# Experts with tokens on the PSUM partitions in the second product, the gate as a scalar per partition

**Profiler page.** The page is one execution under the profiler, slowest core; times in us unless marked ns, Lnnn a source line. Parts: engine busy times, 40 slices in busy tenths (PEclk is TensorE's granted clock), DMA queues, the critical chain, the costliest instruction groups (busy, mean ns, idle before and its releaser), DMA issues. The chain is left out here.

```text
span 714.9 us, 14189 instructions
## 1 busy us (share of the span) xinstructions
PE 618.3 (86%) x5298; PEld 437.6 (61%) x5298; DVE 443.2 (62%) x1237; ACT 379.6 (53%) x842; POOL 134.6 (19%) x193
## 2 busy tenths in 40 slices
PE   4675778789998999989998999899998999789696
PEld 2452556457765677657765776576756686456464
DVE  5555568566756776587667674777558656643401
ACT  3342447246755566556655665456645575355363
POOL 4031231111112021112112202201111202112112
PEclk9556779879999999999999999999999999899899
DMA  6501512110002010211011100201021000000000
GB/s 190 168 15 56 166 43 77 53 45 24 10 22 67 18 30 6 63 38 31 2 52 53 31 1 17 74 16 31 3 67 38 31 2 0 8 1 1 9 0 8
DMA packets 35943, 27.99 MB, mean 39 GB/s; under 512 B 3801, under 2 KB 32481, under 8 KB 35874
## 3 DMA queue, kind: packets, MB, share of 16 engines
q1 hardware_dynamic: 35154, 25.65, 11.9%
q10 hardware_dynamic: 720, 1.44, 0.7%
HBM read 19.73 MB, written 7.34 MB: 38 GB/s over the span
## 5 line engine op out<-in xcount | busy, mean ns | idle before, releaser
L1676 ACT ACTIVATE hh<-pZ,cols 128x256 f32<-128x256 f32 x235 | 111.6, 475 | 99.7 <-PE pZ L1590 98.8
L1618 PE MATMUL pY<-hh,w2e 128*128 128x256 f32 x480 | 148.8, 395 | 0.2 <-DVE ym L1734 0.2
L1771 POOL TENSOR_TENSOR acc<-acc,ym 128x256 f32<-128x256 f32 x64 | 46.7, 729 | 292.4 <-DVE ym L1734 292.4
L1618 PEld LDWEIGHTS pY<-hh,w2e 128*128 128x128 f32 x480 | 74.1, 191 | 11.0 <-issue 2.8
L1588 PE MATMUL pZ<-x6h,w1e 128*128 128x256 f16 x235 | 65.4, 278 | 11.2 <-ACT hh L1676 7.3
L1117 ACT ACTIVATE pr<-sx 128x512 f32<-128x512 f32 x96 | 60.4, 630 | 23.5 <-DVE sx L1271 23.2
L1590 PE MATMUL pZ<-x6h,w1e 128*128 128x256 f16 x235 | 64.3, 274 | 0.0
L1589 PE MATMUL pZ<-x6h,w1e 128*128 128x256 f16 x235 | 64.3, 274 | 0.0
L1519 POOL TENSOR_TENSOR rstd<-ve,half 128x2 f32<-128x2 f32 x40 | 28.2, 706 | 190.7 <-DVE ve L1326 190.6
L873 PEld LDWEIGHTS pG<-vb,pt 128*64 128x64 f32 x1536 | 58.0, 145 | 9.9 <-issue 8.8
L873 PE MATMUL pG<-vb,pt 128*64 128x18 f32 x1536 | 61.9, 216 | 0.1
(11 more groups left out here) (241 smaller groups left out, 1228.4 us busy)
## 6 DMA issues: line engine op xcount, KB each, us to landing
k_scratch<-kh SPq DMA_DIRECT2D x48, 128.0 KB, 1.8
ks<-k_scratch SPq DMA_DIRECT2D x96, 64.0 KB, 2.0
sx<-in_x SPq DMA_DIRECT2D x16, 128.0 KB, 2.9
stage<-in_w1e SPq DMA_DIRECT2D x8, 256.0 KB, 3.3
w2e<-in_w2e SPq DMA_DIRECT2D x8, 256.0 KB, 3.9
xT<-in_xT SPq DMA_DIRECT2D x8, 128.0 KB, 2.3
cT<-in_cT SPq DMA_DIRECT2D x8, 128.0 KB, 2.5
x<-in_x SPq DMA_DIRECT2D x8, 128.0 KB, 2.2
```

The source lines that it names most:

```text
L1618: nc.tensor.matmul(down_bank(k, J, e), k.w2e[:, cols], k.hh[:, e % 2, j, :], start=(j == 0), stop=(j == EB - 1)).then_inc(k.down_b, 1)
L1676: nc.scalar.activation(k.hh[:, e % 2, j, :], up_bank(k, J, n), ACT.Relu, bias=k.cols[:, B1COL + b:B1COL + b + 1]).then_inc(k.up_read, 1)
L1771: Q.tensor_tensor(k.acc[:], k.acc[:], k.ym[:, e % 2, :], ALU.add).then_inc(k.acc_done, 1)
```

**Old kernel.**

- time, median of 3 runs: 719.42 us (717.49 to 725.72)
- the profiled execution: 716.67 us, its span 714.9 us
- mean granted TensorE clock: 0.929
- PE busy: 618.3 us (86%)
- PEld busy: 437.6 us (61%)
- DVE busy: 443.2 us (62%)
- ACT busy: 379.6 us (53%)
- POOL busy: 134.6 us (19%)

**Task.**

```python
gates = softmax(x @ Wg + bg)                                  # 8 experts, per token
hmid = relu(einsum('bsh,ehd->bsed', x, W1) + b1)              # 128 -> 512 per expert
eout = einsum('bsed,edh->bseh', hmid, W2) + b2                # 512 -> 128 per expert
y = einsum('bse,bseh->bsh', gates, eout)
return x + y                                                  # then the layer norm
```

**Modification.** The second product swaps its operands: for each 128 tokens of the job the relu's block `hh` is the weight operand and W2's block moves, so the bank gets tokens on the partitions and output features along them. The gate is then `g[:, t, e]`, one scalar per partition, and VectorE does `xr += bank * gate` in one operation per 128 tokens, straight into the residual. The b2 product is turned in the same way and is added to `xr` first. The fifth unit of each expert, its operands `sel` and `gTh`, the copies to `gB`, `ym`, `acc` and GpSimd's sums, and the transposes at the end are gone. The planned times, which set the merged order on each engine, are new in all tables (START and UNIT are shown; STRETCH, EXPERTS_AFTER, WHEN and NUDGE differ too). The setup loses the load and the cast of `sel`, and two staging views of the convolution's taps that lay in `gB` and `ym` get a tile `taps` of their own.

```diff
@@ -29,8 +29,7 @@
 NB = P // S
 STEPS = 2 * TS
 EB = ED // P
-UNITS = EXPERTS * (EB + 1)
-BLOCKS = EXPERTS * EB
+UNITS = EXPERTS * EB
 LAG = 3
 HB = HIDDEN // P
...
-START = [12.6, 82.225, 149.3, 216.55, 284.95, 353.35, 424.9, 492.525]
+START = [19.0, 88.225, 155.7, 223.35, 291.8, 362.125, 433.525, 500.175]
-UNIT = [1.391, 1.31, 1.313, 1.103, 1.445, 1.298, 1.244, 1.123]
+UNIT = [1.7688, 1.5175, 1.6862, 1.5018, 1.8273, 1.4695, 1.432, 1.5238]
...
@@ -1547,16 +1537,12 @@
 
 def unit(n):
 
-    return n // (EB + 1), n % (EB + 1)
+    return n // EB, n % EB
 
 
 def up_at(J, n, after=0.0):
 
     return J.then(GATES + after, n)
-
-
-def is_block(n):
-    return 0 <= n < UNITS and n % (EB + 1) < EB
 
 
@@ -1591,32 +1577,25 @@
 
     def up(n):
 
+        if n >= up_banks(J):
+            pe.wait_ge(k.up_read, UNITS * J.n + n - up_banks(J) + 1)
+        cols = slice(n * P, (n + 1) * P)
+        mm3(up_bank(k, J, n), (k.w1e[:, 0, cols], k.w1e[:, 1, cols]), (toks(k.x6h[:, 0], s), toks(k.x6h[:, 1], s)),
+            True, True).then_inc(k.up_done, 1)
+
+    def down(n):
+
         e, j = unit(n)
-        first = UNITS * J.n + n
-        if n == 0:
-            pe.wait_ge(k.gT_lo, J.n + 1)
-        if n >= up_banks(J):
-            pe.wait_ge(k.up_read, first - up_banks(J) + 1)
-        bank = up_bank(k, J, n)
-        if j == EB:
-            nc.tensor.matmul(bank, k.sel[:, e, :], k.gTh[:], start=True, stop=True).then_inc(k.up_done, 1)
-        else:
-            cols = slice((EB * e + j) * P, (EB * e + j + 1) * P)
-            mm3(bank, (k.w1e[:, 0, cols], k.w1e[:, 1, cols]), (toks(k.x6h[:, 0], s), toks(k.x6h[:, 1], s)), True, True
-                ).then_inc(k.up_done, 1)
-
-    def down(n):
-
-        e, j = unit(n)
-        b = EB * e + j
         pe.wait_ge(k.up_read, UNITS * J.n + n + 1)
         if n == 0:
             pe.wait_ge(k.acc_init, J.n + 1)
         if j == 0 and e > tail(J):
-            pe.wait_ge(k.y_scaled, EXPERTS * J.n + e - tail(J))
-        cols = slice((EB * e + j) * P, (EB * e + j + 1) * P)
-        nc.tensor.matmul(down_bank(k, J, e), k.w2e[:, cols], k.hh[:, e % 2, j, :], start=(j == 0), stop=(j == EB - 1)
-                         ).then_inc(k.down_b, 1)
+            pe.wait_ge(k.y_added, TS * (EXPERTS * J.n + e - tail(J)))
+        for t in range(TS):
+            last = nc.tensor.matmul(tiles(down_bank(k, J, e))[:, t, :], k.hh[:, e % 2, j, t * P:(t + 1) * P],
+                                    k.w2e[:, n * P:(n + 1) * P], start=(j == 0 and t == 0), stop=(j == EB - 1),
+                                    skip_group_check=True)
+        last.then_inc(k.down_b, 1)
 
     yield J.then(0.2)
...
@@ -1641,39 +1620,30 @@
     yield J.then(3.6)
     pe.wait_ge(k.gT_f32, J.n + 1)
     if J.n:
-        pe.wait_ge(k.m_v, 5 * J.n - 4)
-    nc.tensor.matmul(down_bank(k, J), k.b2[:], k.gT[:], start=True, stop=True).then_inc(k.b2_filled, 1)
+        pe.wait_ge(k.y_added, TS * EXPERTS * J.n)
+    for t in range(TS):
+        last = nc.tensor.matmul(tiles(down_bank(k, J))[:, t, :], k.gT[:, t * P:(t + 1) * P], k.b2[:],
+                                start=True, stop=True)
+    last.then_inc(k.b2_filled, 1)
     for n in range(UNITS + LAG):
         if n < UNITS:
             yield up_at(J, n)
             up(n)
-        if is_block(n - LAG):
+        if n >= LAG:
             yield up_at(J, n, 0.4)
             down(n - LAG)
-    yield up_at(J, UNITS + LAG, 2.5)
-    pe.wait_ge(k.acc_done, EXPERTS * (J.n + 1))
-    for t in range(TS):
-        last = nc.tensor.transpose(down_bank(k, J)[:, t * P:(t + 1) * P], k.acc[:, t * P:(t + 1) * P], ident)
-    last.then_inc(k.y_T, 1)
 
 
 def experts_scalar(nc, act, k, J):
 
-    def gate(n):
-        e, _ = unit(n)
-        act.wait_ge(k.up_done, UNITS * J.n + n + 1)
-        if EXPERTS * J.n + e > 1:
-            act.wait_ge(k.y_scaled, EXPERTS * J.n + e - 1)
-        nc.scalar.copy(k.gB[:, e % 2, :], up_bank(k, J, n)).then_inc(k.up_read, 1)
-
     def hidden(n):
 
         e, j = unit(n)
-        b = EB * e + j
-        act.wait_ge(k.up_done, UNITS * J.n + n + 1)
-        if BLOCKS * J.n + b >= 2 * EB:
-            act.wait_ge(k.down_b, BLOCKS * J.n + b - 2 * EB + 1)
-        nc.scalar.activation(k.hh[:, e % 2, j, :], up_bank(k, J, n), ACT.Relu, bias=k.cols[:, B1COL + b:B1COL + b + 1]
+        first = UNITS * J.n
+        act.wait_ge(k.up_done, first + n + 1)
+        if first + n >= 2 * EB:
+            act.wait_ge(k.down_b, first + n - 2 * EB + 1)
+        nc.scalar.activation(k.hh[:, e % 2, j, :], up_bank(k, J, n), ACT.Relu, bias=k.cols[:, B1COL + n:B1COL + n + 1]
                              ).then_inc(k.up_read, 1)
 
     yield J.then(1.4)
@@ -1683,13 +1653,9 @@
     yield J.then(3.2)
     act.wait_ge(k.gT_made, J.n + 1)
     nc.scalar.copy(k.gT[:], k.pZ[0:EXPERTS, 0:ST]).then_inc(k.gT_f32, 1)
-    nc.scalar.copy(k.gTh[0:EXPERTS, :], k.pZ[0:EXPERTS, 0:ST]).then_inc(k.gT_hi, 1)
     for n in range(UNITS):
         yield up_at(J, n, 0.5)
-        if is_block(n):
-            hidden(n)
-        else:
-            gate(n)
+        hidden(n)
 
 
 def experts_vector(nc, dve, k, J):
@@ -1715,38 +1681,36 @@
     V.reciprocal(k.gm[:, 2, :], k.gm[:, 1, :]).then_inc(k.gate_v, 1)
     yield J.then(2.4)
     dve.wait_ge(k.gate_v, first + 5)
+    if J.n:
+        dve.wait_ge(k.y_added, TS * EXPERTS * J.n)
     V.tensor_tensor(k.g[:], k.ge[:], k.gm[:, 2, :, None].to_broadcast([P, TS, EXPERTS]), ALU.mult
                     ).then_inc(k.gate_v, 1)
-    yield J.then(3.5)
-    dve.wait_ge(k.gT_hi, J.n + 1)
-    V.tensor_tensor(k.gTh[32:32 + EXPERTS, :], k.pZ[0:EXPERTS, 0:ST], k.gTh[0:EXPERTS, :], ALU.subtract
-                    ).then_inc(k.gT_lo, 1)
+    xr = k.xr[:, own(J.s)]
     yield J.then(3.9)
     dve.wait_ge(k.b2_filled, J.n + 1)
-    V.tensor_copy(k.acc[:], down_bank(k, J)).then_inc(k.acc_init, 1)
+    dve.wait_ge(k.xr_done, J.n + 1)
+    V.tensor_tensor(flat(xr), down_bank(k, J), flat(xr), ALU.add).then_inc(k.acc_init, 1)
     for e in range(EXPERTS):
-        yield up_at(J, (EB + 1) * e + EB - 1 + LAG, 1.1)
+        yield up_at(J, EB * e + EB - 1 + LAG, 1.1)
         ge = EXPERTS * J.n + e
         dve.wait_ge(k.down_b, EB * (ge + 1))
-        dve.wait_ge(k.up_read, UNITS * J.n + (EB + 1) * (e + 1))
-        if ge > 1:
-            dve.wait_ge(k.acc_done, ge - 1)
-        V.tensor_tensor(k.ym[:, e % 2, :], down_bank(k, J, e), k.gB[:, e % 2, :], ALU.mult).then_inc(k.y_scaled, 1)
-    yield up_at(J, UNITS + LAG, 3.0)
-    first = 5 * J.n
-    xr = k.xr[:, own(J.s)]
-    dve.wait_ge(k.y_T, J.n + 1)
-    dve.wait_ge(k.xr_done, J.n + 1)
-    V.tensor_tensor(flat(xr), down_bank(k, J), flat(xr), ALU.add).then_inc(k.m_v, 1)
-    yield up_at(J, UNITS + LAG, 3.5)
-    dve.wait_ge(k.m_v, first + 1)
+        if e:
+            dve.wait_ge(k.y_added, TS * ge)
+        else:
+            dve.wait_ge(k.acc_init, J.n + 1)
+        for t in range(TS):
+            V.scalar_tensor_tensor(xr[:, t, :], tiles(down_bank(k, J, e))[:, t, :], k.g[:, t, e:e + 1], xr[:, t, :],
+                                   ALU.mult, ALU.add).then_inc(k.y_added, 1)
+    yield up_at(J, UNITS + LAG, 1.8)
+    first = 4 * J.n
+    dve.wait_ge(k.y_added, TS * EXPERTS * (J.n + 1))
     for t in range(TS):
         V.bn_stats(k.m_st[:, t, :], xr[:, t, :]).then_inc(k.m_v, 1)
-    yield up_at(J, UNITS + LAG, 4.0)
+    yield up_at(J, UNITS + LAG, 2.3)
     for t in range(TS):
-        dve.wait_ge(k.m_v, first + t + 2)
+        dve.wait_ge(k.m_v, first + t + 1)
         V.bn_aggr(k.m_mv[:, t, :], k.m_st[:, t, :]).then_inc(k.m_v, 1)
-    yield up_at(J, UNITS + LAG, 6.0)
+    yield up_at(J, UNITS + LAG, 4.3)
     dve.wait_ge(k.m_ln_rstd, J.n + 1)
     for t in range(TS):
         V.tensor_scalar(xr[:, t, :], xr[:, t, :], k.m_mv[:, t, 0:1], k.m_rstd[:, t:t + 1],
@@ -1762,15 +1726,8 @@
     if J.c:
         pool.wait_ge(k.out_done[s], 16 * J.c)
     Q.tensor_tensor(k.xr[:, own(s)], k.x5[:, own(s)], k.x6[:, own(s)], ALU.add).then_inc(k.xr_done, 1)
-    for e in range(EXPERTS):
-        yield up_at(J, (EB + 1) * e + EB - 1 + LAG, 1.6)
-        ge = EXPERTS * J.n + e
-        pool.wait_ge(k.y_scaled, ge + 1)
-        if ge:
-            pool.wait_ge(k.acc_done, ge)
-        Q.tensor_tensor(k.acc[:], k.acc[:], k.ym[:, e % 2, :], ALU.add).then_inc(k.acc_done, 1)
-    yield up_at(J, UNITS + LAG, 4.5)
-    pool.wait_ge(k.m_v, 5 * J.n + 5)
+    yield up_at(J, UNITS + LAG, 2.8)
+    pool.wait_ge(k.m_v, 4 * J.n + 4)
     Q.tensor_scalar(k.m_ve[:, 0:TS], k.m_mv[:, 0:TS, 1], EPS, None, ALU.add).then_inc(k.m_ln_pool, 1)
     pool.wait_ge(k.m_ln_pool, J.n + 1)
     Q.tensor_tensor(k.m_rstd[:, 0:TS], k.m_ve[:, 0:TS], k.half[:, 0:TS], ALU.pow).then_inc(k.m_ln_rstd, 1)
@@ -1778,7 +1735,7 @@
 
 def experts_sync(nc, sp, k, J, out):
 
-    yield up_at(J, UNITS + LAG, 6.5)
+    yield up_at(J, UNITS + LAG, 4.9)
     sp.wait_ge(k.m_ln_done, TS * (J.n + 1))
     out_d = out.rearrange("b s d -> (b s) d").rearrange("(n t p) d -> n p t d", t=TS, p=P)
```

(50 more changed lines are left out.)

**Forecast.** Where the experts run, TensorE's own in-order stream, busy 86% of the span, was taken as the bound. The terms summed as 719.4 - 20 + 3 + 9 - 1.5 = about 710 us, 8 in 10 between 698 and 722.

**Effect.** Run time went down by 1.2%.

The changed kernel took 710.59 us (median of 4 runs, 707.21 to 715.54) beside 718.45 us of the kernel before, a ratio of 0.9877 (95% interval 0.983 to 0.9924): faster by 1.2%. In later runs it took 709.11 us beside 721.08 us, 0.9864 (0.9829 to 0.99). Medians are over all runs of a kernel, ratios over its runs in the chip's faster state alone.

A forecast was written before the change was run, and what follows sets the result against it.

The forecast's parts named there:

- a removed product: In TensorE's stream, one gate product per expert goes: 0.31 us each, 64 of them, 20 us saved.
- waits: At each expert's bank, released by two VectorE operations: 0.15 us of TensorE waiting for each of 64 experts, 9 us more.
- more passes: Second product as four 128-column passes with weight loads that hide: about 0.01 us times 256 blocks, 3 us more.
- the end of the last job: Last sum and transposes, 1.7 us, go, less 0.2 us for the second VectorE operation: 1.5 us saved.

**Why the prediction was right, and where its terms were not.**

The prediction said 710 us and 710.59 was measured, but its sum is a sum of errors that cancel: of its four terms two were much too large (a removed product at 20 us, waits at 9 us), one came nearly true (more passes, 3 us), one was right in size and left out its neighbours (the end of the last job, 1.5 us), and what was given back to a new schedule was not in it. That the total came out was luck.

The main cause of the gain is that the 64 gate products left TensorE's in-order stream. With only them taken out of the kernel before, it took 706.6 us instead of 719.1 (ratio 0.9833, 0.9775 to 0.9891). With one product of their shape put back ahead of each expert of the changed kernel, it took 723.0 us, 12.4 us more than the changed kernel's 710.6, though ScalarE and GpSimd kept their relief (355.7 and 88.9 us busy against 379.6 and 134.6 in the kernel before; VectorE has none, 446.0 against 443.2).

- **The gate product, predicted at 0.31 us each, 20 us.** Mis-sized: 12 to 12.5 us, 0.19 us each. The size was read from the last job, which runs its experts alone. There the product costs even more, 0.41 us, since the neighbours on both sides are slowed (an expert went from 3.45 to 3.04 us without it). Between attention work less comes back, 0.16 us each. A price from an undisturbed stretch is not the price in the mixed one.
- **Four turned passes for two wide ones, predicted at 3 us.** With the second product turned and nothing else, the kernel before took 723.6 us, 4.5 us more (1.0063, 1.0042 to 1.0085). The mechanism was right: 42 us more of weight loads cost 3.8 us of PE's busy time. The Trainium skill, "TensorE: Matmul & The Clock Gate", section "Step-by-step: what each phase is for", says the same, that the next tile's weights can load while this tile's product runs, and the trace agrees: 0.45 us for four passes with four loads of 194 ns each.
- **Waiting for VectorE's two additions, predicted at 9 us.** This step failed: TensorE waited 1.2 us in the changed kernel, and with one of the two additions left out mean clock times mean span stayed at 648.4 us beside 647.6. The additions take 0.61 us, as foreseen, but in this order other work stands between, so TensorE seldom waits. The mechanism exists: in another merged order (the old table stretched over four units) TensorE waited 17.4 us for them and the kernel took 759.8 us.
- **The end of the last job, predicted at 1.5 us.** From the end of the last second product to the store it was 4.7 us and is 3.2 (707.91 to 712.64, 701.74 to 704.90). What the step left out is that the transposes went in all eight jobs: 3.4 us of PE and 3.1 us of waiting ahead of them. They are part of a gain of 7 to 10 us (in time 10, in clock times span 7) that the same arithmetic in the old order shows beyond the removed products and the turned passes, each measured alone, and that no run isolates.
- **Not predicted: the clock.** With the old merged order and an empty fifth slot the same arithmetic took 697.1 us on the chip on which the changed kernel took 709.1 and the kernel before 721.1. The new planned times were taken for granted as a fit to the new units; they gave back 12 us of the 24 that the change was worth there. Most of the 12 is time at 1.2 GHz: the changed kernel had 119.4 us of it against 94.4 us. Two executions of one list of 847 products that differed in clock (0.70 and 0.76) took 159.5 and 152.2 us, about 0.3 us for each microsecond more at 1.2 GHz, and the four runs of one kernel give 0.39, so the 25 us cost 8 to 10 us, an estimate. Which part of the new order brings the clock down stays open.

The Trainium skill, "TensorE: Matmul & The Clock Gate", section "HAM oscillation — how this bites in real kernels", counts the penalty as the throttled time times one half (1 - 1.2/2.4). By that the 25 us would cost 12.5 us, which is all of the 12.6 us between the two mean spans. The executions of one list above show less, about 0.3 us and not 0.5, and the measurement decides: TensorE waits for others for part of the time, and half of the throttled time is an upper limit here.

Clock alone does not make the gain: mean clock times mean span, which charges the full half, fell from 665.3 to 647.6 us, 17.7 us, where the spans moved by 8.3. At 0.3 to 0.4 us for each microsecond at 1.2 GHz the change would be worth 14 to 16 us at full clock, an estimate.

**What to carry to other kernels.**

Price a removed instruction in the stretch where most of its copies run; the same product cost 0.41 us in the lone last job and 0.19 us on average. When TensorE is the bound and its order is merged from several streams, judge an order by two numbers, the span and the mean granted clock times the span. Where the second was equal and the first was not, most of the difference was time at 1.2 GHz here. Measure what a microsecond at 1.2 GHz costs between two executions of one list before it is all put down to the clock. And when a change also brings a new schedule, run the new arithmetic in the old order, with its places left empty, before the schedule is believed.

**What the runs showed of the hardware that was not expected.**

- One 64-row f16 product of 256 columns among products of 128 rows cost 0.41 us, nearly four times the 0.11 us between starts of the 128-row f16 products of 256 columns: 0.20 us from its predecessor's start instead of 0.11, 0.21 us to the next start, and 0.55 us instead of 0.45 for the four f32 passes behind it.
- The same instructions in the same order had 37.5 us at 1.2 GHz from 102 us on in one execution and 3.4 us in another. Up to the same product, behind 847 others, some 23 us more at 1.2 GHz made 7.3 us. Four runs of one kernel spread from 695.3 to 718.7 us with mean clocks from 0.940 to 0.900, while clock times span stayed within 645.2 and 651.8 us, lowest where the clock was lowest.
- Two falls of the clock in the middle of one execution, at 387 and 547 us, came after 5 us in which PE was busy 3.55 and 3.29 us. Another execution of the same kernel had 3.55 of 5 us up to 392 us and 2.95 of 5 up to 552 us and kept full clock.
